# Cross-attention and FFN on one core: a new order for the second tile's step, between the start of the kernel and its loop

### What does this kernel compute?

```python
def xattn(x, context):                       # x is layer-normed
    q = (x @ Wq).reshape(B, Tq, h, C) * SCALE
    k = (context @ Wk).reshape(B, Tk, h, C) * SCALE
    v = (context @ Wv).reshape(B, Tk, h, C)
    attn = softmax(einsum('bqhc,bkhc->bhqk', q, k), axis=-1)
    return einsum('bhqk,bkhc->bqhc', attn, v).reshape(B, Tq, h * C) @ Wo + bo

def ffn(x):                                  # x is layer-normed
    out_shared = square(relu(xf @ Ws1)) @ Ws2
    top_vals, top_idx = top_k(xf @ Wr, 2)
    prob = trunc(einsum('tk,tke->te', softmax(top_vals), onehot(top_idx)))
    ...                                      # routed experts, weighted by prob
    return out_shared + out_routed

x = x + xattn(layernorm(x), ctx_768)
x = x + ffn(layernorm(x))
```

### What was edited?

On TensorE, the attention of tile 1 is split: products that need only the high part of the turned probabilities come first, the FFN matmuls of tile 0 stand between them, and the products with the low part come later. On ScalarE the copy of `ws2` stands ahead of tile 0's copies, and the second half of tile 2's exponentials stands ahead of tile 1's copies instead of behind them. On VectorE, tile 3's maxima stand right behind the two low parts of tile 1, ahead of all statistics, and the scaled maxima behind one statistic. No arithmetic is added or left out. `step(1, 1)` is thereby written out on ScalarE and VectorE.

```diff
@@ TensorE @@
+            def second_attention():
+
+                def hi_products(c):
+                    hi = pt_hi[:, c * P:(c + 1) * P]
+                    pe.matmul(o_ps[:, 0:D], hi, u_hi[:, 1, c, :], start=c == 0, stop=False)
+                    pe.matmul(o_ps[:, 0:D], hi, u_lo[:, 1, c, :], start=False, stop=False)
+
+                def lo_product(c):
+                    pe.matmul(o_ps[:, 0:D], pt_lo[:, c * P:(c + 1) * P], u_hi[:, 1, c, :], start=False, stop=False)
+
+                pe.wait_ge(pthi_ready, 2)
+                hi_products(0)
+                hi_products(1)
+                ffn(1, 1)
+                pe.wait_ge(ulo_ready[1], 2)
+                hi_products(2)
+                pe.wait_ge(ptlo_ready, 2)
+                for c in range(3):
+                    lo_product(c)
+                hi_products(3)
+                lo_product(3)
+                k = slice(0, KLAST)
+                pe.wait_ge(ptlo_last, 2)
+                three(o_ps[:, 0:D], pt_hi[k, PB:PB + P], pt_lo[k, PB:PB + P],
+                      u_hi[k, 1, KC - 1, :], u_lo[k, 1, KC - 1, :], False, True).then_inc(o_ready, 1)
+
             def step(t, par):
...
+                if isinstance(t, int) and t == 1:
+                    second_attention()
+                    return
                 ffn(t, par)
                 attention(t, par)
@@ ScalarE @@
             exps(2, 0, 0)
+            act.wait_ge(ws2_in, 16)
+            act.activation(ws2_hi[:, :], ws2_sb[:, :], ACT.Copy).then_inc(ws2hi_ready, 1)
             copy_transposes(0, 0)
...
             hi_of_u(1, 1)
-            act.wait_ge(ws2_in, 16)
-            act.activation(ws2_hi[:, :], ws2_sb[:, :], ACT.Copy).then_inc(ws2hi_ready, 1)
-            step(1, 1)
+            exps(2, 0, 1)
+            copy_transposes(1, 1)
+            relu(0, 0)
+            exps(3, 1, 0)
@@ VectorE @@
             attended(0, 0)
-            step(1, 1, TG)
+            reciprocals(2, 0, 1)
+            lo_of_transposes(1, 1)
+            lo_of_last(1, 1)
+            maxima(3, 1)
+            stats_x1(0, 0)
+            neg_maxima(3, 1)
+            stats_x(TG + 1, 1)
+            aggregate_x1(0, 0)
+            dve.wait_ge(bn1_done, TG + 2)
+            aggregate_x(TG + 1, 1)
+            variance_x1(0, 0)
+            variance_x(TG + 1, 1)
+            rvar_x1(0, 0)
+            squares(0, 0)
+            top_logits(0, 0)
+            attended(1, 1)
+            logit_gap(0, 0)
+            reciprocals(3, 1, 0)
```

### What did one profiled run look like?

One profiled execution on the slowest core, in us unless ns is written; L12 is line 12 of the kernel. 1 busy time (PEld: TensorE's weight loads), 2 busy tenths in 40 slices (PEclk: granted clock), 3 DMA queues, 4 the chain that ended last, 5 costly groups with the idle time before them and its releaser, 6 DMA issues.

```text
span 114.8 us, 3106 instructions
## 1 busy us (share of the span) xinstructions
PE 109.6 (95%) x854; PEld 106.0 (92%) x854; DVE 87.6 (76%) x349; ACT 86.0 (75%) x349; POOL 65.5 (57%) x106
## 2 busy tenths in 40 slices
PE   6996999999999989999999999999999999999991
PEld 6894999899998989999999999999999999989980
DVE  1019888569889697797979797977979786979973
ACT  4006925997948979898989789898989888997330
POOL 2005735855362965775676578657756766259341
PEclk9999999999999999999999999999999999999999
DMA  3999999960000200031005000400310050013034
GB/s 102 271 276 412 427 389 409 410 248 3 0 6 0 91 0 3 6 128 55 0 0 183 0 0 16 166 0 0 139 44 0 0 183 3 0 60 123 0 137 137
DMA packets 6391, 12.70 MB, mean 111 GB/s; under 512 B 624, under 2 KB 3184, under 8 KB 6256
## 3 DMA queue, kind: packets, MB, share of 16 engines
q1 hardware_dynamic: 6096, 12.36, 29.5%
q10 hardware_dynamic: 288, 0.26, 0.7%
HBM read 8.42 MB, written 2.10 MB: 92 GB/s over the span
## 4 chain that ended last, share of the span: by engine, by line
PE 76%; DVE 7%; ACT 6%; DMA 5%; issue 2%; SPq 1%; POOL 1%; ACTq 0%; DVEq 0%
PE o_ps L416 8%; PE o_ps L418 7%; PE o_ps L417 7%; PE s_ps L416 7%; PE s_ps L417 7%; PE s_ps L418 7%; PE g_ps L476 6%; DMA wqt_sb<-in_wq_p 5%; PE f_ps L506 4%; ACT probs L690 4%; PE g_ps L489 3%; PE f_ps L416 2%; PE g_ps L430 2%; PE s_ps L602 1%; DVE wq_mean L1056 1%
## 5 line engine op out<-in xcount | busy, mean ns | idle before, releaser
L690 ACT ACTIVATE probs<-s_ps,neg_max,rstd 128x77 f32<-128x77 f32 x112 | 45.4, 428 | 4.0 <-DVE neg_max L927 3.9
L817 POOL TENSOR_TENSOR probs<-probs,recip 128x308 f32<-128x308 f32 x27 | 19.0, 703 | 23.4 <-DVE recip L933 23.4
L690 ACT ACTIVATION_READ_ACCUMULATOR probs<-s_ps,neg_max,rstd 128x1 f32 x112 | 24.3, 217 | 0.0
L416 PE MATMUL o_ps<-u_hi,pt_hi 128*128 128x256 f32 (+1 forms) x80 | 22.7, 284 | 0.2 <-DVE pt_lo L938 0.2
L418 PE MATMUL o_ps<-u_lo,pt_hi 128*128 128x256 f32 (+1 forms) x80 | 22.4, 280 | 0.0
L417 PE MATMUL o_ps<-u_hi,pt_lo 128*128 128x256 f32 (+1 forms) x80 | 22.3, 279 | 0.0
L416 PE MATMUL s_ps<-a_hi,xt_hi 128*128 128x308 f32 x64 | 22.1, 345 | 0.0
L418 PE MATMUL s_ps<-a_lo,xt_hi 128*128 128x308 f32 x64 | 19.4, 303 | 0.0
L417 PE MATMUL s_ps<-a_hi,xt_lo 128*128 128x308 f32 x64 | 19.4, 303 | 0.0
L416 PEld LDWEIGHTS o_ps<-u_hi,pt_hi 128*128 128x128 f32 (+1 forms) x80 | 15.0, 188 | 0.6 <-DVE pt_lo L938 0.6
L417 PEld LDWEIGHTS o_ps<-u_hi,pt_lo 128*128 128x128 f32 (+1 forms) x80 | 15.1, 189 | 0.0
(11 more groups left out here) (190 smaller groups left out, 271.3 us busy)
## 6 DMA issues: line engine op xcount, KB each, us to landing
xt_sb<-in_xt_p SPq DMA_DIRECT2D x4, 512.0 KB, 12.0
x_sb<-in_x_p SPq DMA_DIRECT2D x4, 512.0 KB, 13.0
x_sb<-x_tr SPq DMA_DIRECT2D x7, 256.0 KB, 2.4
out<-y_sb SPq DMA_DIRECT2D x6, 256.0 KB, 2.3
wqt_sb<-in_wq_p SPq DMA_DIRECT2D x4, 256.0 KB, 6.4
wo_sb<-in_wo_p SPq DMA_DIRECT2D x1, 1024.0 KB, 10.5
wk_sb<-in_wk_p SPq DMA_DIRECT2D x1, 512.0 KB, 4.0
wv_sb<-in_wv_p SPq DMA_DIRECT2D x1, 512.0 KB, 8.6
```

What stands on the lines that cost most here:

```text
L416: pe.matmul(out_ap, hi, rhs_hi, start=first, stop=False)
L690: e = act.activation(probs_of(t)[:, par, h * TK:(h + 1) * TK], s_ps[:, 2 * par + half, (h - half * H // 2) * TK:(h - half * H // 2 + 1) * TK],
L817: pool.tensor_tensor(rows, rows, recip[:, par, hs].unsqueeze(2).broadcast_to([P, H // 2, TK]), ALU.mult).then_inc(probs_ready, 1)
```

### What were the times without the change?

| what | value |
|---|---|
| time, median of 3 runs | 116.62 us (116.12 to 116.72) |
| profiled execution, span | 114.8 us |
| TensorE busy | 109.6 us (95%) |
| VectorE busy | 87.6 us (76%) |
| ScalarE busy | 86.0 us (75%) |
| GpSimd busy | 65.5 us (57%) |
| chain that ended last, by engine | PE 76%, DVE 7%, ACT 6%, DMA 5%, issue 2% |
| first transpose of tiles 1, 2, 3, 4, 5 on TensorE | 33.27, 37.52, 43.44, 48.71, 53.93 us |
| ScalarE, the four exponentials of one half-tile (tile 3, first half) | 37.31 to 38.90 us |
| ScalarE's wait before tile 0's copies (from 27.74 us) | 0.81 us |

### What was predicted before the run?

The prediction took the chain through ScalarE and VectorE to tile 2's last low part, not TensorE's own gain, to set the time: 116.62 - 0.50 = 116.1 us, 8 times in 10 between 115.5 and 116.6.

### What happened to the run time?

The edit hardly moved the run time (-0.47%).

The changed kernel takes 115.94 us (median) against 116.33 us for the kernel before, timed beside it: a ratio of 0.9953, with a 95% interval from 0.9933 to 0.9972. By the ratio that is 0.55 us, between 0.33 and 0.78. The medians count all 22 runs of each kernel and are 0.39 us apart; the ratio is that of the fast runs alone, as some executions fall in a slower state (two of the changed kernel's, at a granted clock of 0.985 and 118.05 and 118.31 us). The profiled execution spans 114.0 us instead of 114.8; TensorE is busy 109.4 us (96%).

What follows compares the result with a forecast made beforehand.

Steps and rivals of the forecast that it cites:

- The main cause: VectorE, ahead of tile 3's exponentials: scaled maxima at about 36.55 us instead of 37.05, so exponentials and tile 2's low parts 0.50 earlier.
- VectorE's chain sets the gain: Tile 2's step: TensorE gains more but waits longer for the last low part, so VectorE's chain gives 0.50 us.
- The step that was wrong: TensorE, tile 2's step: attention ends some 0.3 us earlier, the normalised-half wait goes, the wait for the last low part grows.
- case for a slower end: Loop: later tile 0 squares and tile 1 x1 on VectorE cost 0.1 us per step, 1.2 in all, giving 117.3; slower 0.08.
- The step that was short: ScalarE: tile 2's second exponentials, about 1.6 us, fit its 1.68 us wait; tile 1's copies should start no later.
- the forecast's chain: ScalarE and VectorE: tile 1's high copy, low parts, statistics, tile 3's maxima and exponentials, tile 2's copies and low parts; 0.50 us shorter.

### Why was the prediction right, and where a step of it was wrong?

The time. Forecast were 116.1 us, 0.50 below 116.62. Measured were 115.94 against 116.33 us for the kernel before beside it; the ratio is 0.9953 (0.9933 to 0.9972), or 0.55 us. So the gain was met; that the time itself came out 0.16 us under the forecast has to do with the kernel before, which ran 0.29 us faster than the 116.62 that the sum started from. In the traces, from tile 1's first transpose to tile 3's, 10.17 us became 9.67: 0.50 us.

The main cause. The changed order lets tile 3's exponentials start 0.49 us earlier (4.04 to 3.55 us behind tile 1's first transpose), because VectorE makes tile 3's maxima ahead of the statistics; tile 2's copies, low parts and the matmuls on TensorE that wait for these low parts (the second FFN matmuls of tile 0) follow, the matmuls 0.51 us earlier (8.00 to 7.49). That needs a second thing, that tile 2's second exponentials are out of the way. With VectorE's order put back alone, the stretch took 10.13 us and the kernel 1.0023 of the time before (0.9996 to 1.0050). With the exponentials put back alone, it took 10.07 us, at 1.0000 (0.9975 to 1.0025). Two chains end at the same place, tile 2's low parts on VectorE, and the later one counts: before the change that of tile 3's scaled maxima, and when that is shortened alone, mainly the other, through GpSimd, with which the low parts start only 0.18 us sooner (with VectorE's order as the only one of the three the stretch took 10.05 us). So the gain can't be divided between the two moves: in the whole stretch ScalarE's without VectorE's brings 0.04 us, VectorE's without ScalarE's 0.10 to 0.12, both together 0.50. Up to the FFN matmuls these are 0.10, 0.17 to 0.18 and 0.51; behind them TensorE took 2.23 or 2.24 us with one of the moves alone and 2.17 or 2.18 before and with both, and the cause of these 0.06 us stays open.

The step that said VectorE's chain sets the gain, and not TensorE's order, held. With TensorE's split attention alone taken back, the stretch took the same 9.67 us. TensorE is busy 95% of the span, and the order that was changed on it brought nothing, because behind it TensorE waits for VectorE's low part either way (0.31 us of weight load with the split attention, 0.21 without). The Trainium skill, "Perfetto Trace Analysis", section "Optimization Strategy", advises to find the gaps on the engine under optimisation, and what blocks it there, and to make those dependencies start sooner. This trace agrees: the gaps were the one ahead of the FFN matmuls, which shrank from 0.50 to 0.31 us of weight load, and the 0.27 us for the normalised half, which went, and both by work moved on VectorE and ScalarE.

The step that was wrong: TensorE would gain more than 0.50 us (0.3 from the attention and the 0.27 of the wait for the normalised half), and then wait longer than before for tile 2's last low part. Its attention of tile 1 did end earlier (tile 2's transposes start 3.89 instead of 4.25 us behind tile 1's first transpose, 0.36), and that wait (0.27 us of weight load) went. But TensorE then met tile 0's squares (the squared ReLU of its FFN), which VectorE now makes 0.18 us later (4.23 instead of 4.05), and stood 0.19 us of weight load for them, so that it came to the first FFN matmuls, right ahead of that place, only 0.31 us earlier (7.07 to 6.76). The last low part came 0.50 us earlier, so the wait there became shorter, 0.31 us of weight load and not 0.50. The late squares, which the prediction named only in its case for a slower end, were a real delay, and TensorE gained about 0.26 us less ahead of that place than forecast (0.31 against 0.57); what was left of its wait was still enough for VectorE's chain to set the gain.

The step that was short: the move of tile 2's second exponentials ahead of tile 1's copies was counted as harmless (the copies "should start no later") and as the end of a wait on TensorE; GpSimd stands nowhere in the forecast's chain. The move does more. The reciprocal of those exponentials releases GpSimd's normalising, behind it on GpSimd stand the residual and the `rstd` of the next tiles, and VectorE's loop starts with a wait for that `rstd`. With the exponentials at their old place and the new order on VectorE, VectorE stood until 39.30 us for it, though the high copy was there at 39.06. With that one wait moved to where its result is used, the low part started 0.20 us sooner and the stretch fell from 10.07 to 9.80 us (0.07 of it behind the FFN matmuls, for the reason left open above), while TensorE's 0.40 us wait for the normalised half stayed. The other 0.13 us to 9.67 are tile 2's high copy: it starts 0.08 us later, behind exponentials that are 0.09 later, and takes 0.65 us instead of 0.60, for which no row gives the reason.

The case for a slower end, 0.1 us per step in the loop because of VectorE's later squares and `x1`, did not come: from tile 3's first transpose to tile 15's the loop took 60.71 us before and 60.63 after.

### What carries over to other kernels?

When one chain ahead of a tuned loop is shortened, look for the next chain that ends at the same instruction, in-order engines with no apparent part in it included: here an engine 57% busy (GpSimd) held a small result behind two larger operations, and shortening the chain that the forecast followed, without the other, brought 0.12 of 0.50 us. An order changed on the busiest engine is worth nothing as long as a wait stands behind it that takes up what it gains (here 0.00 of 0.50 us). To measure half a microsecond, compare the traces between two marks around the change: the arrival of the first weights alone moved the whole trace by 0.16 us.

### What did the runs show of the hardware that was not expected?

In the kernel with tile 2's second exponentials at their old place and VectorE's wait for `rstd` moved from the head of the loop to right ahead of the scaled maxima, that operation of 128x8 elements takes 0.68 to 0.72 us in every second step of the loop, and 0.23 in the others and 0.22 or 0.23 in the changed kernel. Timelines of VectorE and GpSimd of the kernel with the late wait:
```profile
41.30 0.72 DVE L959 TENSOR_SCALAR neg_max<-row_max,rstd 128x8 f32<-128x8 f32 x1
...
46.98 0.23 DVE L959 TENSOR_SCALAR neg_max<-row_max,rstd 128x8 f32<-128x8 f32 x1
...
52.43 0.68 DVE L959 TENSOR_SCALAR neg_max<-row_max,rstd 128x8 f32<-128x8 f32 x1
```
```profile
41.29 0.70 POOL L849 TENSOR_TENSOR probs<-probs,recip 128x308 f32<-128x308 f32 x1 [0.72 <-DVE recip L965]
...
47.06 0.71 POOL L849 TENSOR_TENSOR probs<-probs,recip 128x308 f32<-128x308 f32 x1 [0.99 <-DVE recip L965]
...
52.39 0.70 POOL L849 TENSOR_TENSOR probs<-probs,recip 128x308 f32<-128x308 f32 x1 [0.83 <-DVE recip L965]
```
Timelines of VectorE and GpSimd of the changed kernel:
```profile
51.96 0.23 DVE L959 TENSOR_SCALAR neg_max<-row_max,rstd 128x8 f32<-128x8 f32 x1
```
```profile
52.08 0.70 POOL L849 TENSOR_TENSOR probs<-probs,recip 128x308 f32<-128x308 f32 x1 [0.83 <-DVE recip L965]
```
Where it starts just ahead of GpSimd's normalising (46.98 against 47.06, 51.96 against 52.08) it takes 0.23 us; where it starts 0.01 to 0.04 us behind it, it ends with it (53.11 and 53.09). That looks as if VectorE's operation, when it comes second, were held until GpSimd's is through. The Trainium skill, "SBUF — State Buffer", section "Who interferes with whom", states that VectorE and GpSimd share a pair of SBUF ports, that a VectorE `tensor_scalar` can run in a mode that takes it when its operands meet the mode's conditions, and that whichever issues first then holds it for its whole instruction. The scaled maxima are a `tensor_scalar` on SBUF, and their long times agree with that; that GpSimd is held in the other order these rows don't show (0.71 and 0.70 us). No experiment took the two apart, and the wait for `rstd` stands ahead of just the long ones, so here only the coincidence is shown. In that kernel TensorE waits 0.40 to 0.44 us (0.60 to 0.64 of weight load) for the last low part in each of the five loop steps behind a long one; from tile 3's first transpose to tile 15's it takes 63.61 us instead of 60.63, and the execution took 118.66 us. That the long operations cause these waits was not tested on its own.
